# The last unit's second layer in a mixture-of-experts kernel: two tiles started on three of four hidden chunks

**Profile.** The page is one execution under the profiler, slowest core; times in us unless marked ns, Lnnn a source line. Parts: engine busy times, 40 slices in busy tenths (PEclk is TensorE's granted clock), DMA queues, the critical chain, the costliest instruction groups (busy, mean ns, idle before and its releaser), DMA issues.

```text
span 824.5 us, 16539 instructions
## 1 busy us (share of the span) xinstructions
PE 766.4 (93%) x4067; PEld 653.8 (79%) x4068; DVE 463.4 (56%) x927; ACT 417.9 (51%) x691; POOL 304.1 (37%) x287
## 2 busy tenths in 40 slices
PE   8999996189999999999998999999999999999984
PEld 3666754178889889988887988898998888898873
DVE  3899885337556554556457555547346464646431
ACT  4577553036546454555556545537355554546431
POOL 0157766622332423421521443323342243325212
PEclk9999997599999999999999999999999999999997
DMA  8657743235757755655847864637545464544323
GB/s 288 222 191 231 237 122 113 43 105 154 168 128 225 155 124 140 127 149 156 205 92 212 216 131 102 156 99 175 127 90 144 99 181 115 159 115 76 38 26 39
DMA packets 107768, 117.02 MB, mean 142 GB/s; under 512 B 11808, under 2 KB 77344, under 8 KB 107744
## 3 DMA queue, kind: packets, MB, share of 16 engines
q1 hardware_dynamic: 88896, 77.32, 30.5%
q0 software_dynamic: 18848, 39.40, 24.7%
HBM read 88.06 MB, written 28.94 MB: 142 GB/s over the span
## 4 chain that ended last, share of the span: by engine, by line
PE 82%; issue 7%; DVE 3%; DMA 3%; ACT 2%; POOL 1%; ACTq 0%; DVEq 0%; POOLq 0%; another core or an unknown queue 0%; SPq 0%
PE ps L553 40%; PE ps L500 24%; PE ps L408 7%; PE ps L396 5%; PE ps L479 4%; DMA xg<-rows,srcI 2%; PE ps L425 1%; DVE W1l L1086 1%; PE ps L391 1%; PE ps L416 1%; POOL out L1228 1%; DVE bv L1075 0%; ACT bw L724 0%; DMA ys<-rows,src 0%; DVE ps L1048 0%
## 5 line engine op out<-in xcount | busy, mean ns | idle before, releaser
L553 PE MATMUL ps<-xTh,W1h 128*128 x768 | 257.8, 336 | 12.0 <-issue 6.5
L553 PE MATMUL ps<-xTh,W1l 128*128 x768 | 250.3, 326 | 0.0
L553 PE MATMUL ps<-xTl,W1h 128*128 x768 | 250.2, 326 | 0.0
L1228 POOL DMA_INDIRECT out<-ys,dgI x75 | 118.5, 1580 | 311.9 <-ACT ys L702 292.3
L553 PEld LDWEIGHTS ps<-xTh,W1h 128*128 128x128 f32 x768 | 144.6, 188 | 22.1 <-issue 17.6
L553 PEld LDWEIGHTS ps<-xTh,W1l 128*128 128x128 f32 x768 | 144.6, 188 | 5.1
L553 PEld LDWEIGHTS ps<-xTl,W1h 128*128 128x128 f32 x768 | 144.9, 189 | 4.5
L702 ACT ACTIVATE ys<-ps,dgI 128x512 f32<-128x512 f32 x75 | 51.8, 690 | 142.1 <-DVE ps L1048 138.1
L500 PE MATMUL ps<-W2h,hTh 128*128 x300 | 118.5, 395 | 3.4 <-DVE hTl L1081 3.2
L500 PE MATMUL ps<-W2h,hTl 128*128 x300 | 118.1, 394 | 0.0
L500 PE MATMUL ps<-W2l,hTh 128*128 x300 | 118.0, 393 | 0.0
(11 more groups left out here) (147 smaller groups left out, 951.7 us busy)
## 6 DMA issues: line engine op xcount, KB each, us to landing
W1f<-in_wts SPq DMA_DIRECT2D x64, 512.0 KB
W2f<-in_wts SPq DMA_DIRECT2D x32, 512.0 KB
X<-in_x SPq DMA_DIRECT2D x8, 512.0 KB, 6.5
Kt<-in_ctx SPq DMA_DIRECT2D x8, 512.0 KB
Vt<-in_ctxT SPq DMA_DIRECT2D x8, 512.0 KB
rows<-tt SPq DMA_DIRECT2D x8, 512.0 KB
out<-base SPq DMA_DIRECT2D x8, 512.0 KB
b2s<-in_bias SPq DMA_DIRECT2D x16, 256.0 KB
```

Source lines behind the costliest of these rows:

```text
L553: m = e.matmul(P_[i % 2][:, 0:32 * w], (W1h, W1l)[wl][:, i, 2 * k + h, :], (xTh, xTl)[xl][:, bass.ds(par, 1), k, 0:32 * w], start=(t == 0) ...
L1228: e.indirect_dma_start(out, bass.IndirectOffsetOnAxis(dgI[:, j, 0:1].bitcast(I32), axis=0), ys[j][:], None, compute_op=ALU.add).then_inc(d ...
```

**Timings so far.**

- median of 3 runs: 821.39 us (820.71 to 821.41)
- the profiled execution: 826.44 us, span 824.5 us
- granted TensorE clock, mean: 0.973
- TensorE matmul busy: 766.4 us, 93% of the span
- VectorE, ScalarE, GpSimd busy: 463.4, 417.9, 304.1 us
- share of L500 and L553 in the chain that ended last: 24% and 40%

**Task.**

```python
    x = x + tanh(g_xattn[0]) * xattn(layernorm(x), ctx, ctx)
    x = x + tanh(g_ffn[0]) * ffn(layernorm(x), ...)

    def ffn(x, norm_w, gate_w, gate_b, w1, b1, w2, b2):
        t = rmsnorm(x) * norm_w                            # 2048 rows of 512
        vals, idx = top_k(t @ gate_w.T + gate_b, 4)
        G = scatter(softmax(vals))                         # 2048 x 16
        h = einsum('mh,eoh->emo', t, w1) + b1[:, None, :]
        a = minimum(h[..., ::2], 7.0)
        b = clip(h[..., 1::2], -7.0, 7.0)
        act = a * sigmoid(1.702 * a) * (b + 1.0)           # 512 hidden values
        y = einsum('emi,edi->emd', act, w2) + b2[:, None, :]
        return x + einsum('me,emd->md', G, y)
```

**Change tried.** The call of `second_layer` behind the loop is replaced by code of its own. It waits for chunks 0 to 2 of the hidden values, adds these up for tiles 0 and 1 (18 matmuls in two PSUM banks), waits for chunk 3, adds it to tiles 0 and 1 (3 matmuls each), and then does tiles 2 and 3 whole, as far as the unit has them. The number of matmuls, their operands, the order of the sum within a tile, and everything on the other engines stay as they are.

```diff
-            second_layer(e.snap(n * 4 + 4))
+            y_ = e.snap(was[F_X], min_val=0, max_val=E - 1)
+            slot = e.snap(was[F_S2], min_val=0, max_val=1)
+            nt = e.snap(was[F_NT], min_val=0, max_val=4)
+
+            def chunk(j, c):
+                for t, (hl, wl) in enumerate(PASSES):
+                    m = e.matmul(PY[j][:], (hTh, hTl)[hl][:, c, 128 * j:128 * j + 128], (W2h, W2l)[wl][:, bass.ds(slot, 1), H * c:H * c + H],
+                                 start=(c == 0 and t == 0), stop=(c == 3 and t == 2))
+                return m
+
+            e.wait_ge(e_lo2, e.snap(y_ * N2 + N2))
+            e.wait_ge(e_ys, e.snap(e.snap(done, min_val=0, max_val=NTILES) + 4))
+            e.wait_ge(e_hl, e.snap(n * 4 + 3))
+            e.sem_inc(e_gp, 1)
+            for j in range(2):
+                with e.If(nt > j):
+                    for c in range(3):
+                        chunk(j, c)
+            e.wait_ge(e_hl, e.snap(n * 4 + 4))
+            e.sem_inc(e_gp, 1)
+            for j in range(4):
+                with e.If(nt > j):
+                    if j == 3:
+                        e.wait_ge(e_ys, e.snap(e.snap(done, min_val=0, max_val=NTILES) + 5))
+                        e.sem_inc(e_gp, 1)
+                    for c in range(0 if j >= 2 else 3, 4):
+                        m = chunk(j, c)
+                    m.then_inc(e_l2, 1)
```

**Estimate beforehand.** TensorE's last layer, then GpSimd's store issue, was taken to set the end: 3.0 us from the pause and 3.2 from the clock, less about 0.6 on GpSimd, gain 5.5; 821.4 - 5.5 = 815.9, with new code 816.0 us, range 815.0 to 818.4.

**Effect.** Change in run time: -0.32%.

Over 15 timed executions each, the kernel went from 821.62 us (819.49 to 823.08) to 818.70 us (818.26 to 820.73): ratio 0.9968, 95% interval 0.9960 to 0.9976. It is faster by 2.9 us on the medians, about 2.0 to 3.3 us by the interval. 5.5 us were forecast; 818.7 lies 0.3 us above the range, which ended at 818.4.

What follows compares the result with a forecast made beforehand.

Steps and rivals of the forecast that it cites:

- The pause goes: TensorE before the last layer: 18 matmuls start at 798.35 us, the second wait costs nothing; 3.0 us won.
- The strongest counter-case: Behind the loop: fetching new code stops TensorE some 3 us, clock falls, 822 us; chances: same 0.05, slower 0.02.
- The clock gives another 3.2 us: Last layer on TensorE: without the pause the clock stays at 1.00, all 36 matmuls take 0.226 us; 3.2 us won.
- GpSimd gives back about 0.6 us: Last three stores: following each other at 1.87 to 2.15 us, the third comes at 809.2 to 809.75, not 808.85.
- Everything behind the last store stays as it is: End of the kernel: unstated assumption that the 5.5 us won by the last store's issue all reach the end.

**Why the prediction of 816.0 us was wrong, though the kernel became faster.**

The main cause of the measured gain of 2.9 us (821.62 to 818.70, ratio 0.9968, 0.9960 to 0.9976) is that TensorE no longer stands still for 2.98 us before the last layer. It starts 0.24 us after the first layer, on the three chunks of hidden values that are there. When the new code waited for the fourth chunk as before, the kernel took 823.15 us, against 819.06 with the early start and all else equal: the gain was gone. The forecast gain of 5.5 us was missed mainly because the loss of clock behind the pause was counted at 3.2 us from one trace, and a typical execution loses 1.2 to 1.7 us there.

The prediction was 816.0 us, with a range of 815.0 to 818.4, from four steps. Several of the kernels named here carry one register operation more for each unit (an expert's index held at zero or above), which costs nothing that can be measured: a copy of the kernel before with it took 822.11 us beside 821.60, ratio 1.0003 (0.9987 to 1.0019).

**The pause goes: right, and about 0.5 us too large.** It expected 18 matmuls to fill the time until the last chunk is there, and no second wait. The trace shows 36 matmuls without a gap after a step of 0.24 us, at a granted clock of 1.00. The layer takes 8.4 to 8.5 us instead of the 8.1 forecast, since the time for the matmuls was taken as 36 spacings of 0.226 us, without the longer first and last one. With the 0.24 us, the layer ends 8.7 us after the first layer, not 8.15. The strongest counter-case, that stepping into code behind the loop would stop TensorE for some 3 us, did not occur.

**The clock gives another 3.2 us: this step failed.** It was read from one execution, in which 13 of the 36 matmuls behind the pause took 0.6 us or more and the layer 11.31 us. Even there the clock's part was 2.85 us, against a layer of 8.46 us without a slow matmul. Other executions show other numbers:

| kernel | pause, us | matmuls of 0.6 us or more | last layer, us |
|---|---|---|---|
| before, first trace | 2.98 | 13 | 11.31 |
| the same work, second trace | 2.99 | 7 | 9.96 |
| the same work, one store left out | 2.99 | 6 | 9.81 |
| new code, waiting for the fourth chunk | 3.18 | 0 | 8.5 |
| pause filled with other matmuls | 0.40 | 0 | 8.46 |

With the pause filled and nothing started earlier, the kernel took 820.37 us, against 821.60 for the kernel before and 822.11 for its copy with the held index: 1.2 to 1.7 us, about half of 3.2. The new code with and without the early start (819.06 and 823.15 us) differs by 4.1 us, of which their traces give 2.9 to the pause, so 1.2 are left for the clock, as an estimate. In a single execution the new code had a pause of 3.18 us and no slow matmul; it was the fastest of 12, 2.0 us below their median. The Trainium skill, in "TensorE: Matmul & The Clock Gate", Part 1, says of a kernel's start that the number of slow matmuls changes from run to run, and gives 6, 11 or 14 for one kernel. The traces here show the same behind a pause in mid-kernel, with 13, 7 and 6 for the same work.

**GpSimd gives back about 0.6 us: right in mechanism, but 0.4 us in size.** The stores follow each other at 1.85 to 1.87 us, with 0.30 us between them, and the last one starts 11.5 us after the first layer's end, where 10.9 to 11.4 were forecast. With the store of tile 1 left out GpSimd waits for ScalarE again, and the last one starts after 11.1 us.

**Everything behind the last store stays as it is: wrong by 0.4 to 0.7 us.** This was taken for granted. With the stores 2.7 us or more apart the span ends 9.5 to 9.6 us after the last store's start (814.99 to 824.5, 810.47 to 820.0, 809.64 to 819.2). With the stores 1.86 us apart it ends 10.0 to 10.3 us after it (807.23 to 817.2 and 807.37 to 817.6 with the early start, 809.04 to 819.3 without). With one of the three left out it is 9.4 us. The DMA shares show why: the data of the three stores then moves without a gap (DMA share 0.95 over 6.4 us, against 0.80 over 7.8 us before). It takes 2.1 us for each, where GpSimd starts one every 1.86 us, so one store's data waits behind another's.

With the second trace of the old work as the starting point, whose execution (821.91 us) lies near its median (822.11), the sum comes out: 15.3 us from the first layer's end to the last store's start, against 11.5 after, is 3.8 us; less the 0.4 to 0.7 us behind the last store's start makes 3.1 to 3.4 us, and the copy with the held index and the changed kernel with it differ by 822.11 - 819.06 = 3.05 us. The sum leaves out the 0.6 us by which the loop took longer in the changed kernel's trace.

The new code cost nothing elsewhere: from the first matmul of the loop to the end of the last first layer the traces show 625.1 to 625.4 us for the kernel before, its copies and the new code without the early start, and 625.7 to 626.0 for the changed kernel and also for the old code with the filled pause. A loss of some 2 us, which would have explained the missing gain as well, is not there.

There was a warning in what stood ahead of the prediction: the profiled execution took 826.44 us where the median was 821.39. Later traces show what most of those 5 us were: the loop of units started at 172.97 us, in the others at 169.5 to 170.1, and the clock behind the pause cost 1.35 us more than in the second trace. A size was taken from an execution that was not typical in just the quantity that mattered. The other 3 us arose ahead of the loop and have nothing to do with the change, so comparing the spans of the two traces (7.3 us) would have misled further.

**What to carry to other kernels.**

In these traces the clock loss behind the same short pause changed from one execution to the next. Before such a loss goes into a sum, compare the profiled execution's time with the median, and give the term a range from nothing to what the trace shows (here about half of it was the typical value). Filling the pause with matmuls on constants measures the clock's part by itself. Where a change brings several last stores closer together, count both the issuing engine's time for each store (1.86 us here) and the DMA engines' time for its data (2.1 us here), and take the larger: here 1 us of some 4 went back that way.

**What was not expected of the hardware.**

- The same TensorE pause of 2.98 to 2.99 us was followed by 13, 7 and 6 matmuls of 0.6 us or more in three executions. One of 3.18 us, in front of the new code, was followed by none, at a granted clock of 1.00 throughout. Slow matmuls start 0.43 us apart, the others 0.23 us.
- Three adding stores of 128 rows of 512 floats whose starts are 1.86 us apart keep the DMA engines busy without a gap, 2.1 us for each, and the execution ends 0.4 to 0.8 us later, counted from the last one's start, than with stores 2.7 us or more apart.
- Stepping out of the loop into code not run before cost TensorE 0.24 to 0.25 us, about what it lost in the kernel before between the end of the `hTl` that it waited for and its next matmul (0.23 to 0.24 us).
